# Attention maxima and low-order scores in half-height row tiles of the array, with the maxima subtracted on VectorE

**Profiler page.** How to read it: one execution, slowest core, us unless ns; L and a number is a source line. 1 busy time by engine, 2 the same in 40 slices (tenths; PEclk the granted TensorE clock), 3 DMA queues, 4 the chain that set the end, 5 groups by cost and what they waited for, 6 DMA issues and landing times.

```text
span 475.0 us, 5197 instructions; the slowest of 8 cores (472.5 to 475.0 us)
## 1 busy us (share of the span) xinstructions
PE 459.4 (97%) x1960; PEld 305.4 (64%) x1960; DVE 259.2 (55%) x392; ACT 210.2 (44%) x254; POOL 266.8 (56%) x125
## 2 busy tenths in 40 slices
PE   5889999999999999999999999999999999999995
PEld 5767756666665666666565666666575656656584
DVE  4878454466375465645653754655456558432344
ACT  1435653545536445444445364464444482343010
POOL 2862177564745675664656447656646867659300
PEclk9889999999999999999999999999999999999999
DMA  8501101101100110101011001101001101001016
GB/s 233 171 2 33 35 0 34 35 22 35 56 0 2 56 34 1 57 0 34 24 33 43 14 0 57 33 2 56 0 8 50 35 22 34 6 29 57 0 50 239
DMA packets 9337, 19.39 MB, mean 41 GB/s; under 512 B 2048, under 2 KB 2272, under 8 KB 9312
## 3 DMA queue, kind: packets, MB, share of 16 engines
q1 hardware_dynamic: 9312, 19.06, 12.9%
HBM read 15.81 MB, written 3.19 MB: 40 GB/s over the span
## 4 chain that ended last, share of the span: by engine, by line
PE 91%; DVE 5%; DMA 1%; ACT 1%; issue 1%; SPq 0%; POOL 0%; POOLq 0%
PE ps_c L716 20%; PE ps_o L772 19%; PE ps_m L743 10%; PE ps_s L881 10%; PE ps_c L720 10%; PE ps_s L883 9%; PE ps_c L786 3%; PE ps_c L788 2%; PE ps_c L787 2%; DVE o_all L546 2%; DMA xy<-x_dram 1%; PE ps_c L760 1%; DVE st L522 1%; PE ps_o L716 1%; DVE nmx_half L579 1%
## 5 line engine op out<-in xcount | busy, mean ns | idle before, releaser
L379 POOL TENSOR_TENSOR sums<-sums,p_f 128x1024 f32<-128x1024 f32 x72 | 172.1, 2391 | 86.1 <-ACT p_f L501 84.3
L579 DVE TENSOR_REDUCE nmx_half<-ps_m 128x1 f32<-128x512 f32 x184 | 118.5, 686 | 98.8 <-PE ps_m L743 97.7
L501 ACT ACTIVATE p_f<-ps_s 128x1024 f32<-128x1024 f32 x96 | 98.5, 1026 | 141.0 <-PE ps_s L883 139.8
L772 PE MATMUL ps_o<-p_f,v 128*64 128x512 f32 x384 | 93.0, 605 | 0.0
L379 POOL TENSOR_TENSOR sums<-p_f 128x1024 f32<-128x1024 f32 x12 | 28.7, 2388 | 67.8 <-ACT p_f L501 67.8
L743 PE MATMUL ps_m<-ka,qa 128*128 128x512 f32 x184 | 63.0, 413 | 0.4
L881 PE MATMUL ps_s<-qa,ka 128*128 128x512 f32 x192 | 62.7, 408 | 0.0
L716 PE MATMUL ps_c<-xh,wqk_h 128*128 128x512 f32 x144 | 58.6, 407 | 2.6 <-ACT xh L426 2.5
L883 PE MATMUL ps_s<-qb,kb 65*128 65x512 f32 x192 | 60.3, 395 | 0.0
L716 PE MATMUL ps_c<-xh,wqk_l 128*128 128x512 f32 x144 | 57.0, 396 | 0.0
L720 PE MATMUL ps_c<-xl,wqk_h 128*128 128x512 f32 x144 | 56.3, 399 | 0.0
(11 more groups left out here) (160 smaller groups left out, 538.0 us busy)
## 6 DMA issues: line engine op xcount, KB each, us to landing
w_raw<-w_qk_dram SPq DMA_DIRECT2D x12, 384.0 KB, 3.0
rcp<-inv_scratch SPq DMA_DIRECT2D x24, 128.0 KB, 2.9
out_dram<-xy SPq DMA_DIRECT2D x12, 256.0 KB, 2.2
xy<-x_dram SPq DMA_DIRECT2D x5, 512.0 KB, 10.2
w_raw<-w_out_dram SPq DMA_DIRECT2D x6, 384.0 KB, 3.2
w_raw<-w_v_dram SPq DMA_DIRECT2D x4, 384.0 KB, 3.0
xy<-x_dram SPq DMA_DIRECT2D x2, 256.0 KB, 6.8
v_t<-w_v_dram SPq DMA_DIRECT2D x1, 384.0 KB, 8.7
```

The costliest lines, as they stand in the source:

```text
L379: nc.gpsimd.tensor_tensor(sums[:], p_f[:, (s - 1) % PF, :] if t == 1 else sums[:], p_f[:, s % PF, :], ALU.add).then_inc(p_sum, 1)
L501: nc.scalar.activation(p_f[:, s % PF, :], ps_s[:], ACT.Exp, scale=SCALE).then_inc(p_exp, 1)
L579: nc.vector.tensor_reduce(nmx_half[:, m, i:i + 1], bank[:, half_of(i)], AX_X, ALU.max, negate=True).then_inc(max_done, 1)
L772: last = nc.tensor.matmul(ps_o[i * D:(i + 1) * D, half_of(h)], v[:, n % 2, t, h, :], p_f[:, u % PF, half_of(i)], start=(t == 0), stop=(t = ...
```

**Old kernel.**

- three runs: 477.56 us median, 476.5 to 493.47
- profiled execution: 476.81 us; span of its slowest core 475.0 us
- spans of the eight cores: 472.5 to 475.0 us, granted clock 0.990 to 0.996
- TensorE matmuls busy: 459.4 us, 97%
- VectorE / ScalarE / GpSimd busy: 259.2 / 210.2 / 266.8 us
- chain of work that ended last: TensorE 91%, VectorE 5%

**Reference program.**

```python
xn = group_norm(x, 32 groups)                 # x: 8 x 768 x 32 x 32, tokens S = 1024 per element
q, k, v = split(tokens(xn) @ in_proj_w.T + in_proj_b)      # 12 heads of 64
scores = q @ k.T / sqrt(64)                   # 12 x 1024 x 1024 per element
attn = softmax(scores)                        # over the keys
out = (attn @ v) @ out_proj_w.T + out_proj_b
return x + out
```

**Modification.** The maxima are taken from high part times high part alone (64 rows), as two matmuls that sit in different row halves of the array: rows 0 to 63 (`qa` with `kb`, the copy of k's high part) for the first 512 keys and rows 64 to 127 for the others, into two banks. The third term of the scores is split in the same way, with `qb` holding the queries' low part of the first half in rows 0 to 63 and of the second half in rows 64 to 127. The row of ones, the row of maxima and its DMA are gone. Instead, eight transposes of a broadcast column spread the maxima of a head over all partitions of `ps_m`, ScalarE copies them to `shift`, and VectorE adds `shift` to each step's scores on their way from PSUM to SBUF, where ScalarE takes the exponential in place. A maxima tile is now reduced by one instruction of 1024 columns instead of two of 512 with a fold. Several of VectorE's and TensorE's instructions move by some steps. In the diff, declarations and constants are left out.

```diff
 
         qa = sb("qa", [P, 2, S], F32R)
         ka = sb("ka", [P, 2, S], F32R)
-        qb = sb("qb", [P, 2, S], F32R)
+        qb = sb("qb", [P, 2, HALF], F32R)
         kb = sb("kb", [P, 2, S], F32R)
         v = sb("v", [P, 2, KT, 2, D])
-        wo_own = [sb(f"wo_own_{part}", [P, UNIT], F32R) for part in ("h", "l")]
+        wo_own = [sb(f"wo_own_{part}", [P, UNIT], F32R) for part in ("h", "l", "last")]
         v_t = sb("v_t", [P, S])
         p_f = sb("p_f", [P, PF, S])
         sums = sb("sums", [P, S])
         o_all = sb("o_all", [P, PAIRS, S])
         rcp = sb("rcp", [P, HALF])
-        nmx_half = sb("nmx_half", [P, KT, NH])
         nmx = sb("nmx", [P, KT])
-        max_row = sb("max_row", [KT, P], F32R)
+        shift = sb("shift", [P, 2, S])
         part = sb("part", [P, BLOCKS])
         den = sb("den", [BLOCKS, BLOCK])
         inv_row = sb("inv_row", [BLOCKS, BLOCK])
...
                         sp.dma_start(xy[:, j, half_of(i)], x_dram[j // GT, :, j % GT, half_of(i)]).then_inc(x_half_in[i], 16)
                 else:
                     sp.dma_start(xy[:, j, :], x_dram[j // GT, :, j % GT, :]).then_inc(x_in[j], 16)
-
-            def turn_max(hd):
-
-                sp.wait_ge(max_copied, hd + 1)
-                sp.dma_start(qb[D:D + 1, hd % 2, :].bitcast(F32).rearrange("o (t p) -> o t p", p=P),
-                             max_row[:].bitcast(F32)).then_inc(max_in, 16)
 
             def spread_rcp(hd):
 
...
                 name, hd, i = c
                 nc.scalar.activation(kb[0:D, hd % 2, half_of(i)], ka[D:P, hd % 2, half_of(i)], ACT.Copy).then_inc(k_dup, 1)
 
+            def copy_maxima(hd):
+                act.wait_ge(max_turned, hd + 1)
+
+                wait(act, shifted, KT * (hd - 1))
+                nc.scalar.activation(shift[:, hd % 2, :], ps_m[:], ACT.Copy).then_inc(max_copied, 1)
+
             def read_v(c):
                 name, n, i = c
                 act.wait_ge(chain_done, number[c] + 1)
...
             v_take(chains[3])
             read_qk(chains[4])
             read_qk(chains[5])
+            copy_maxima(0)
 
             for s in range(TILES + 2):
                 n, g = divmod(s, 2 * KT)
@@ -493,16 +486,14 @@
                 if n + 1 < PAIRS and t == 6:
                     v_take(("v", n + 1, hd % 2))
                 if s < TILES:
-                    act.wait_ge(scores, s + 1)
-
-                    wait(act, pv, s - PF + 1)
-                    if s >= PF:
-                        act.wait_ge(p_sum, added(s - PF if (s - PF) % KT else s - PF + 1))
-                    nc.scalar.activation(p_f[:, s % PF, :], ps_s[:], ACT.Exp, scale=SCALE).then_inc(p_exp, 1)
+                    act.wait_ge(shifted, s + 1)
+                    nc.scalar.activation(p_f[:, s % PF, :], p_f[:, s % PF, :], ACT.Exp, scale=SCALE).then_inc(p_exp, 1)
+                if t == 7 and hd + 1 < HEADS:
+                    copy_maxima(hd + 1)
                 if t == 1 and 1 <= hd < HEADS - 1:
                     read_qk(("qk", hd + 1, 1))
-                if t in (3, 4) and hd + 1 < HEADS:
-                    duplicate_k(("qk", hd + 1, t - 3))
+                if t in (1, 3) and hd + 1 < HEADS:
+                    duplicate_k(("qk", hd + 1, t // 2))
                 if s in O_HIGH:
                     o_high(O_HIGH[s])
                 if s + 1 in unit_at:
...
                 name, hd, i = c
                 h = hd % 2
                 dve.wait_ge(qk_hi, 2 * nth(c))
-                nc.vector.scalar_tensor_tensor(qb[0:D, h, half_of(i)], bank_of(c)[0:D, :], ball[0:D, hd:hd + 1],
+                nc.vector.scalar_tensor_tensor(qb[i * D:(i + 1) * D, h, :], bank_of(c)[0:D, :], ball[0:D, hd:hd + 1],
                                                qa[0:D, h, half_of(i)].bitcast(F32), ALU.add, ALU.subtract).then_inc(qk_read, 1)
 
             def normalise(hd):
...
                                             rcp[i * D:(i + 1) * D, :], ALU.mult).then_inc(o_norm, 1)
 
             def maximum(hd, m, bank):
-                for i in range(NH):
-                    dve.wait_ge(max_ready, NH * (KT * hd + m) + i + 1)
-                    nc.vector.tensor_reduce(nmx_half[:, m, i:i + 1], bank[:, half_of(i)], AX_X, ALU.max,
-                                            negate=True).then_inc(max_done, 1)
-
-            def fold_maxima(hd):
-
-                dve.wait_ge(max_done, NH * KT * (hd + 1))
-                nc.vector.tensor_reduce(nmx[:], nmx_half[:], AX_X, ALU.min).then_inc(max_folded, 1)
-
-            def copy_maxima(hd):
-                dve.wait_ge(max_turned, hd + 1)
-                nc.vector.tensor_copy(max_row[:], ps_m[0:KT, 0:P]).then_inc(max_copied, 1)
+                dve.wait_ge(max_ready, KT * hd + m + 1)
+                nc.vector.tensor_reduce(nmx[:, m:m + 1], bank[:], AX_X, ALU.max, negate=True).then_inc(max_done, 1)
+
+            def subtract_maxima(s):
+                dve.wait_ge(scores, s + 1)
+                if s % KT == 0:
+                    dve.wait_ge(max_copied, s // KT + 1)
+
+                wait(dve, pv, s - PF + 1)
+                if s >= PF:
+                    dve.wait_ge(p_sum, added(s - PF if (s - PF) % KT else s - PF + 1))
+                nc.vector.tensor_tensor(p_f[:, s % PF, :], ps_s[:], shift[:, s // KT % 2, :], ALU.add).then_inc(shifted, 1)
 
             def o_low(n):
                 dve.wait_ge(o_hi, n + 1)
...
                 n, g = divmod(s, 2 * KT)
                 hd, t = divmod(s, KT)
                 maxes = MAXES.get(t, ()) if hd + 1 < HEADS else ()
+                if s < TILES:
+                    subtract_maxima(s)
                 if s in O_LOW_DVE:
                     o_low(O_LOW_DVE[s])
                 for c, k in out_steps.get(s - 1, ()):
@@ -642,13 +632,17 @@
 
                     dve.wait_ge(max_copied, min(hd + 1, HEADS))
                     nc.vector.transpose(ps_m[:], sums[:]).then_inc(sums_turned, 1)
+                if t == 0 and 1 <= hd < HEADS - 1:
+                    read_k(("qk", hd + 1, 0))
+                    read_q(("qk", hd + 1, 0))
+                if hd and t == 1:
                     dve.wait_ge(sums_turned, hd)
                     nc.vector.tensor_reduce(part[:], ps_m[:].rearrange("p (c k) -> p c k", k=BLOCK), AX_X,
                                             ALU.add).then_inc(part_done, 1)
-                if t == 0 and 1 <= hd < HEADS - 1:
-                    read_k(("qk", hd + 1, 0))
-                    read_q(("qk", hd + 1, 0))
-                if hd and t == 0:
+                if t == 1 and 1 <= hd < HEADS - 1:
+                    read_k(("qk", hd + 1, 1))
+                    read_q(("qk", hd + 1, 1))
+                if hd and t == (2 if hd < HEADS else 1):
                     dve.wait_ge(part_turned, hd)
                     nc.vector.tensor_reduce(den[:], ps_m[0:BLOCKS, 0:P].rearrange("c (b k) -> c k b", k=BLOCK), AX_X,
                                             ALU.add).then_inc(den_done, 1)
@@ -656,16 +650,9 @@
 
                     wait(dve, inv_out, 16 * (hd - 1))
                     nc.vector.reciprocal(inv_row[:], den[:]).then_inc(inv_copied, 1)
-                if t == 1 and 1 <= hd < HEADS - 1:
-                    read_k(("qk", hd + 1, 1))
-                    read_q(("qk", hd + 1, 1))
                 for m in maxes[0:1]:
                     maximum(hd + 1, m, ps_m)
-                if t == 6 and hd + 1 < HEADS:
-                    fold_maxima(hd + 1)
-                if t == 6 and hd + 1 < HEADS:
-                    copy_maxima(hd + 1)
-                if hd and t == 4:
+                if hd and t == (7 if hd < HEADS - 2 else 4):
                     normalise(hd - 1)
                 for m in maxes[1:]:
                     maximum(hd + 1, m, ps_m)
...
 
                 h = hd % 2
                 if m == 0:
-                    pe.wait_ge(k_low, NH * (hd + 1))
+                    pe.wait_ge(k_dup, NH * hd + 1)
                     pe.wait_ge(q_dup, NH * (hd + 1))
-                for i in range(NH):
-
-                    wait(pe, max_done, NH * (KT * hd + m - (1 if hd else 2)) + i + 1)
-                    nc.tensor.matmul(bank[:, half_of(i)], qa[:, h, m * P:(m + 1) * P], ka[:, h, half_of(i)], start=True,
-                                     stop=True).then_inc(max_ready, 1)
+
+                wait(pe, max_done, KT * hd + m - (0 if hd else 1))
+                for i, (rows, keys) in enumerate(((slice(0, D), kb), (slice(D, P), ka))):
+                    last = nc.tensor.matmul(bank[:, half_of(i)], qa[rows, h, m * P:(m + 1) * P], keys[rows, h, half_of(i)],
+                                            start=True, stop=True)
+                last.then_inc(max_ready, 1)
 
             def next_max(hd, m):
                 if m == 0:
@@ -750,8 +738,10 @@
                 max_tile(hd, m, ps_m)
 
             def turn_max(hd):
-                pe.wait_ge(max_folded, hd + 1)
-                nc.tensor.transpose(ps_m[0:KT, 0:P], nmx[:], ident[:]).then_inc(max_turned, 1)
```

(42 more changed lines are left out.)

**Estimate beforehand.** TensorE was taken to bound the heads: 30.3 us of work plus 6.4 of waits on VectorE made 36.7 a head, 3.7 longer ten times, less about 2 in the last: 512 us, lowered to 505, range 486 to 520.

**Effect.** The edit cost 13.0% of the run time.

| | before | after |
|---|---|---|
| median of the runs | 477.38 us | 539.22 us (537.82 to 539.53) |
| profiled execution: span, slowest core | 475.0 us | 537.7 us |
| granted clock of the cores | 0.990 to 0.996 | 0.970 to 0.981 |
| TensorE busy | 459.4 us | 495.4 us |
| VectorE busy | 259.2 us | 354.7 us |

The kernel became slower: the ratio is 1.130, with a 95% interval of 1.127 to 1.133. "One steady head" is the time from the end of the first exponential of a head to that of the next; heads 2 to 9 repeat it within 0.1 us, except where the clock falls.

What follows compares the result with a forecast made beforehand.

Steps and rivals of the forecast that it cites:

- Direction: Whole kernel: slower at 0.75, within 2% at 0.12, faster at 0.13.
- VectorE's price: VectorE's subtraction of 1024 columns: about 1.25 us each, 10 us a head, bringing VectorE to 27 us of the head.
- What TensorE saves: Maxima tiles and third terms: sixteen K = 64 pairs side by side each save a 0.23 us slot, 3.7 us a head.
- the value products: Precedent for pairs running side by side: these already do so by columns, four instructions of two records each in 1.94 us.
- The waits: TensorE waiting on VectorE's in-order queue through one head: 0.9, 1.0, 1.4, 1.0 and 2.1 us, together 6.4 us.
- TensorE's own work: TensorE in one head: 3.7 us saved by pairs, 1.0 given back by seven more transposes, leaving about 30.3 us.
- The places: Waits in steps 4 and 5, around steps 6 and 7 and the turn, around partial sums, and in steps 2 and 3.
- The sum over the kernel: Ten heads each 3.7 us longer, the last head gaining about 2: 512 us, lowered to 505.
- the discount: Whole kernel: hand counts of waits tend to add up overlapping delays, so 512 us was lowered to 505.
- a gain of 2: The last head, which has no maxima, gains about 2 us.

**Why the prediction was wrong in its size.**

**The main cause of the outcome.** The change made the kernel 61.8 us slower (477.4 to 539.2 us) mainly because 96 subtractions of 1.22 us went into VectorE's in-order queue, between reductions that TensorE waits for, in a loop with one scores buffer and one maxima buffer. With the subtraction cut from 1024 columns to 128, and all handoffs and orders kept, the kernel took 505.9 us: 33.3 of the 61.8 us are the length of that one instruction, though VectorE was busy for only 66% of the span. With all row tiles undone and the subtraction kept, the kernel was no faster (538.7 us).

**Direction, and VectorE's price: right.** The forecast was slower, because VectorE's queue would hold TensorE up while it is far from full. The subtraction was put at 1.25 us and measured 1.22.

**What TensorE saves: wrong, in sign.** The prediction let each pair of 64-row matmuls cost one slot of 0.23 us instead of two, 3.7 us less a head. The two do start together, but with the row tiles alone, without the subtraction, a head grew from 32.9 to 34.1 us: the pairs gave back 4.0 us and the matmuls around them started 5.2 us later. The price is the change of height: cutting one row (65 to 64) from two matmuls a step, without running them side by side, lengthened the head by 1.9 us and the kernel from 476.1 to about 499 us, as weights of the other height are not loaded while the matmul before the change runs. Consecutive matmuls start 0.23 us apart at 128 rows; the first behind a change, in either direction, starts after 0.32 us and the second after 0.335. A pair alone between full-height matmuls costs 0.62 us by these starts, where two full-height ones cost 0.46. The prediction argued from the value products, which run side by side by columns. In the profile before, their row gave no such saving: eight records in 1.94 us are 0.24 us each, one pair following another after 0.43 us (their operands are plain float32, so they are not the same form). And they pay at both ends:

```profile
234.35 0.20 PEld L772 LDWEIGHTS ps_o<-p_f,v 128*64 128x64 f32 x4 [0.36 <-issue]
...
236.22 0.30 PEld L743 LDWEIGHTS ps_m<-ka,qa 128*128 128x128 f32 x2 [0.81 <-issue]
```

TensorE's weight loads stand idle ahead of them for 0.36 us and behind them for 0.81 ("issue"), and the matmul after them starts 0.52 us after the last of them. The Trainium skill, in "TensorEngine Tiling (Array Packing)", section "Tiling Modes", says that changing the tiling mode, not just the tile, drains TensorE; the trace agrees, with 0.32 us into the 64-row form and 0.425 out of a pair against 0.23. The Trainium skill's page "TensorE: Matmul & The Clock Gate", section "Why this matters for your kernels", puts a single matmul of 32 rows at the time of one of 128; for 64 rows the trace agrees, as the second matmul behind a change starts 0.335 us after the first at 64 rows and 0.337 at 128.

**The waits: too large by about what the tiles were too small.** The prediction followed both queues and came to 6.4 us of waits a head, on top of 30.3 us of TensorE's own work. Row tiles alone make a head of 34.1 us, the eight transposes in place of one add 0.8 (seven more starts, 0.116 us apart), and the changed kernel's head took 37.1: 2.2 us of added waits. Since TensorE's own work grew instead of shrinking, it had less time to wait in. With the row tiles undone its own work is about 33.7 us (32.9 and 0.8) and the head took 37.9, so the waits were 4.1: the less TensorE has to do, the longer it waits for VectorE. The places were named rightly: before the first maxima matmul of a head, 1.16 us for the reciprocal, and before most maxima matmuls that follow scores, about 0.4 us. With the reciprocal put ahead of the subtraction the head fell by 0.75 us and the kernel to 528.7 us. The two errors, 4.6 us too little work and 4.2 too much waiting, cancel: the head was forecast at 36.7 us and took 37.1. That this came out so close is luck, though a loop that holds the head near 37 us whatever TensorE has to do works towards it.

**The sum over the kernel: the step that put the time out of range.** The prediction took 512 us from ten heads of 3.7 us less two in the last, and lowered it to 505, with an upper end of 520, on the thought that waits counted overlap. The heads did not bear out the discount: the first ten lost 44.7 us together, where 37 was forecast ahead of it, some 5 of them in three heads with a part at the lower clock. And it left out both ends. Until the end of the first exponential 5.7 us were added. ScalarE began its last two reads of projections at 55.70 us instead of 52.38, and only behind them, from 57.78 on, copied the spread maxima (1.03 us), though the transposes had ended at 53.6; then it waited 1.36 us for the first subtraction. With the short subtraction the first exponential ended at 61.0 us as well, so this stage hardly depends on the subtraction's length; why the reads came later was not separated. From the eleventh head to the end 12.2 us were added, where the forecast had at most one longer head and a gain of 2: there VectorE also adds the parts of the output projection, and TensorE waited 2.19, 1.98 and 2.53 us at a time for it. With the short subtraction that stretch lost only about 2 us, so this too goes with the subtraction's length, in part by way of the clock.

**The clock: not in the forecast.** The cores of the changed kernel were granted 0.970 to 0.981 on average against 0.990 to 0.996 before. In single heads the clock went from 2.4 to 1.2 GHz for a part of the head, and these took 38.7 us instead of 37.1; in the eleventh head, where TensorE was busy 38.4 of 44.5 us and waited up to 2.2 us at a time for VectorE, the mean was 0.92. As an estimate from the mean clocks this is some (0.990 - 0.970) x 537.7 = 11 us on the slowest core and (0.990 - 0.981) x 534 = 5 us on most others. With the short subtraction the cores kept 0.990 to 0.996, and with the reciprocal put first 0.979 to 0.990. But with all matmuls at full height, where the waits were longer, they had 0.984 to 0.990, so the length of the waits alone does not explain the falls, and their cause stays open.

**What stays open.** Of the 61.8 us, 33.3 are the subtraction's length. Of what is left with the short subtraction, 2.3 us a steady head, the row tiles make 1.15 and the transposes 0.8; the later first exponential makes 5.5 us once. Row tiles alone cost about 14 us in a kernel without the subtraction, and nothing net in one with it, so such shares hold only for the order in which the parts are taken away. The whole-tile reductions and the moved instructions were not tried by themselves.

**What to carry to other kernels.**

Before a K = 64 pair is counted as half price, count what surrounds it: every change of height cost 0.2 us over the next two matmuls, and a pair alone between full-height matmuls took 0.62 us where two had taken 0.46. By the same starts two pairs in a row about break even, as an estimate (0.09 + 0.33 + 0.425 + 0.11 = 0.96 us against 0.92); longer rows of pairs, where a gain would have to come from, were not measured. Before work is moved to an engine with idle time, look at what waits for that engine in order: VectorE at 55% busy could not take 1.2 us a step without holding TensorE up, because the next scores and the next maxima each waited for its queue. And forecast the first and last stages by themselves; here they held 18 of 62 us.

**What the runs showed of the hardware that had not been expected.**

- The first matmul behind a change between 128 and 64 rows, in either direction, starts 0.32 us after the one before it instead of 0.23, and the second 0.335 us after the first, at 64 and at 128 rows alike; 65 rows behave like 128 (0.23 us).
- The weights of the first matmul behind such a change are loaded only when that matmul starts, while between matmuls of 128 rows they are loaded during the matmul before (0.19 us).
- The two matmuls of a row-tile pair start within 0.01 us of each other; the next full-height matmul starts 0.425 us after the pair, and the one behind it again 0.34 us later.
- A kernel that leaves out one row of 65 in 192 of its matmuls, and the row of maxima with its DMA, took about 499 us instead of 476.
